# One register load of ten values per eight tiles on TensorE, and twelve read-back buffers

## The chip, the core and the metric

The kernel runs on one core of one Trainium2 chip. The metric is the device time of one execution in microseconds (us). TensorE (PE) multiplies and transposes, VectorE (DVE), ScalarE (ACT) and GpSimd (POOL) do the rest, and SyncE (SP) issues nearly all transfers. Each engine has a sequencer that works through the engine's program in order: in the rows its own work stands as PEldq, SPq, POOLq and so on, and that of the engine's datapath as PE, DVE, ACT, POOL. PEld is TensorE's load of weights, which overlaps its matmuls.

## The reference, cut to what matters

The reference is one transformer layer on 2048 tokens of 256 values: a windowed attention, then a mixture of experts with 16 experts, of which each token uses 4, and two shared experts. The part that the change touches is the last one:

```python
topk_weight, topk_idx = _route(hidden, gate_weight, bias)      # 4 of 16 experts for each token
g = jnp.einsum('th,nfh->ntf', hidden, gate_w)                  # h = 256, f = 128
u = jnp.einsum('th,nfh->ntf', hidden, up_w)
act = jax.nn.silu(g) * u
routed = jnp.einsum('ntf,nhf,tn->th', act, down_w, weight_matrix)
out = routed + _swiglu(hidden, sh_gate_w, sh_up_w, sh_down_w)
x = x + gb * out
```

The reference multiplies every token by every expert and weighs 12 of 16 with zero. The kernel computes the four that count.

## The kernel before

The attention and the routing run over 16 tiles of 128 tokens. Each token's row is scattered to DRAM once for each of its four experts, so that `z_dram` holds the tokens sorted by expert. A table of 80 tiles says for each tile of 128 sorted rows where it starts and which expert it belongs to. The table is a tensor in on-chip memory, `reg_row[row, lag, position]`: row 0 is the tile's start, row 1 the expert number times 512 (the place of its gate and up weights in `w_f`), row 2 the expert number times 256 (the place of its down weights), row 3 the expert. It is held in copies shifted by 0, 1 and 3 positions (the lag), since an engine works on tile t-1 or t-3 when it is at turn t.

The routed tiles are a software pipeline over the turns t, made by `ftiles`: eight turns written out, a hardware loop of nine rounds of eight turns (`Fori`, line 347), and four turns behind it. On TensorE one turn (`tiles`, lines 1527 to 1568) is: two transposes of tile t (line 1541), the gate and up products of tile t-1 (line 1551), one transpose of tile t-2 (line 1560), and the down product of tile t-3 (line 1567). ACT scales the transposed halves and takes the silu (lines 1167, 1175), DVE multiplies, copies and weighs (lines 959, 966, 973), POOL reads each row's weight and place and scatters the 128 results of the tile to `y_dram` by token (line 596), and SP loads the rows of tile t ahead (line 457).

The products of lines 1551 and 1567 read `w_f` at an address from a register. `registers` (line 385) loads eight entries of the table into eight registers by one TENSOR_LOAD instruction (line 387). TensorE does this twice for eight turns, ahead of turn 8m: row 1 at lag 1 for the eight gate and up places, row 2 at lag 3 for the eight down places. That is two TENSOR_LOADs ahead of the loop (line 1520, between `down(5)` and `finish(2, 0)`), two at the head of each of the nine rounds, and two behind the loop ahead of turn 80, 22 in all. SP and POOL each load their eight values for eight tiles by a TENSOR_LOAD of their own.

Behind the routed tiles SP waits until all 80 tiles are stored, and reads the results back, 128 tokens at a time: each token has four rows of 256 values that stand together in `y_dram`, so that a read-back is 128 x 1024 values, 512 KB. The read-backs use the space of the expert weights in `w_f`, which is free by then, as four buffers (`yc`). The first four are issued at once (line 464). Then SP waits for each token tile to be done (`s_c3`), issues its store to `out` (line 467) and, into the buffer that this sets free, the read-back four tiles later (line 470). DVE adds the four rows up and adds them to `x_all` by three instructions (`add_routed`, lines 981, 983 and 985). Between these it works for the last 512 tokens of the shared experts (lines 816, 823 and 828).

Of the kernel before, what the change touches and what calls it, by code (L numbers as in the profile page):

```python
# [19 lines left out]
P = 128  # L20
S = 2048
D = 256
KD = D // P
# [4 lines left out]
NT = S // P  # L28
# [8 lines left out]
NE, TOPK, NGRP, TOPG, EPG = 16, 4, 4, 2, 4  # L37
ROUTED_SCALE = 2.5
F = 128
# [9 lines left out]
FT = TOPK * S // P + NE  # L49
UN = 8  # L50
SKIP = 1.0e6
RBM = 4
BATCHES = [(0, 4), (4, 4), (8, 2), (10, 2), (12, 2), (14, 2)]
GU = KD * 2 * F
WCOLS = NF * GU + NF * D
WCH = WCOLS // NT
DOWN0 = NF * GU
# [9 lines left out]
C_SEG = C_BASE + NE  # L67
C_TOK = C_SEG + RBM * NE
C_P = C_TOK + NT
# [54 lines left out]
def build(nc, x, wqkv, wo, rms_w, gate_weight, bias, wbig, c, wmod, cf, cb, out):  # L124
    z_dram = nc.dram_tensor("tokens_by_expert", (ZROWS, ZW), F32, kind="Internal").ap()
    y_dram = nc.dram_tensor("results_by_token", (S * TOPK, D), F32, kind="Internal").ap()
    with ExitStack() as ctx:
# [31 lines left out]
        cum = sb("cum", [P, NT + 1, NE], BF16)  # L159
        key = sb("key", [P, RBM * NE])  # L160
        ktop = sb("ktop", [P, RBM, 8])
        idx = sb("idx", [P, NT, TOPK], I32)
# [3 lines left out]
        reg_row = sb("reg_row", [4, 4, P], I32)  # L166
# [120 lines left out]
        s_fw = sem("tile_weights_taken")  # L287
        s_fx = sem("tile_places_taken")
        s_fys = [sem(f"tile_stored{i}") for i in range(4)]
        s_yl = [sem(f"results_loaded{i}") for i in range(4)]  # L290
        s_c1 = sem("results_halved")
        s_c2 = sem("results_summed")
        s_c3 = sem("tokens_done")
# [12 lines left out]

        HW = RBM * NE
        r_bufs = sb("r_bufs", [P, 7 * HW])
        gtmp = sb("gtmp", [P, RBM * 28])
        r_ex = sb("r_ex", [P, 2, HW])  # L310
# [3 lines left out]
        BK_FT, BK_FG, BK_FA, BK_FY = 0, 4, 6, 2  # L314
# [9 lines left out]
        fsl, fa, fat = (tile_bufs[:, 512 + 256 * i:768 + 256 * i].rearrange("p (s t) -> p s t", s=2) for i in range(3))  # L324
        fy = scratch[:, 2048:3072].rearrange("p (s d) -> p s d", s=4)
        wsel = sb("wsel", [P, UN])
        isel = sb("isel", [P, UN], I32)
        yc = w_f[:, 0:4 * TOPK * D].rearrange("p (s n) -> p s n", s=4)

        MOD_STEPS, COPY_STEPS, WO_STEPS, COL_STEPS, SETUP_STEPS = 6, 9, 14, 19, 23  # L330
        ONES = 12
# [50 lines left out]

            return 32 * (n // 3 + 1) - (16 if n % 3 == 0 else 0)

        def registers(engine, row, lag, t, top):

            return nc.values_load_multi_w_load_instructions(
                reg_row[row:row + 1, lag, bass.ds(t.times(1), UN)], [engine], min_val=0, max_val=top,
                skip_runtime_bounds_check_because="the table of tiles holds no greater value")[1]

        @block.sync
        def _(sp):
# [67 lines left out]

            for i in range(4):
                sp.wait_ge(s_fys[i], 16 * FT // 4)
            for t in range(4):
                sp.dma_start(yc[:, t, :], y_dram[TOPK * P * t:TOPK * P * (t + 1), :].rearrange("(p k) d -> p (k d)", k=TOPK)).then_inc(s_yl[t], 16)
            for t in range(NT):
                sp.wait_ge(s_c3, t + 1)
                sp.dma_start(out[P * t:P * (t + 1), :], x_all[:, t, :]).then_inc(s_out, 16)
                if t + 4 < NT:
                    n = t + 4
                    sp.dma_start(yc[:, t % 4, :], y_dram[TOPK * P * n:TOPK * P * (n + 1), :].rearrange("(p k) d -> p (k d)", k=TOPK)).then_inc(s_yl[t % 4], 16)  # L470
            sp.wait_ge(s_out, 16 * NT)


# [131 lines left out]
        def _(dve):  # L605
# [370 lines left out]
            ftiles(dve, halves)  # L976

            def add_routed(t):
                y_ = yc[:, t % 4, :]
                dve.wait_ge(s_yl[t % 4], 16 * (t // 4) + 16)  # L980
                v.tensor_tensor(y_[:, 0:2 * D], y_[:, 0:2 * D], y_[:, 2 * D:4 * D], ALU.add).then_inc(s_c1, 1)  # L981
                dve.wait_ge(s_c1, t + 1)
                v.tensor_tensor(y_[:, 0:D], y_[:, 0:D], y_[:, D:2 * D], ALU.add).then_inc(s_c2, 1)
                dve.wait_ge(s_c2, t + 1)
                v.tensor_tensor(x_all[:, t, :], x_all[:, t, :], y_[:, 0:D], ALU.add).then_inc(s_c3, 1)
# [199 lines left out]
        def _(pe):  # L1185
            mm = nc.tensor.matmul
# [5 lines left out]
            for i in range(4):  # L1192
                for k in range(KD):
                    last = mm(banks[BK_A][:, M_AT + i:M_AT + i + 1], wmod_a[:, k, P * i:P * (i + 1)], silu_c[:, 1, k:k + 1],
                              start=(k == 0), stop=(k == KD - 1))
# [205 lines left out]
            def body(j):  # L1401
# [92 lines left out]
                if j == NT + 5:  # L1494
# [22 lines left out]
            down(5)  # L1517

            pe.wait_ge(s_reg, 3)
            offs = [registers(mybir.EngineType.PE, 1, 1, Tile(0, 0), (NE - 1) * GU),  # L1520
                    registers(mybir.EngineType.PE, 2, 3, Tile(0, 0), (NE - 1) * D)]
            finish(2, 0)
            finish(2, 1)
            pe.wait_ge(s_wgb, 8)
            pe.wait_ge(s_fin, 2 * NCA)

            def tiles(t, j):
                if j is None or j < FT:
                    if t.d % UN == 0 and j != 0:
                        offs[0] = registers(mybir.EngineType.PE, 1, 1, t, (NE - 1) * GU)  # L1530
                        offs[1] = registers(mybir.EngineType.PE, 2, 3, t, (NE - 1) * D)
                elif j == FT:
                    offs[0] = registers(mybir.EngineType.PE, 1, 1, t, (NE - 1) * GU)
                    offs[1] = registers(mybir.EngineType.PE, 2, 3, t, (NE - 1) * D)
                if flive(j, 0):
                    i = t.d % 2
                    pe.wait_ge(s_zl[t.d % UN], turn(t, UN, 16, 16))
                    if fafter(j, 2):
                        pe.wait_ge(s_fh1, t.times(1, -1))
                    for k in range(KD):  # L1540
                        last = tr(banks[BK_FT + i][:, P * k:P * (k + 1)], xt[:, t.d % UN, P * k:P * (k + 1)], ident)  # L1541
                    last.then_inc(s_ft, 1)
                if flive(j, 1):
                    u = t + (-1)
                    i = u.d % 2
                    pe.wait_ge(s_fh0, u.times(1, 1))
                    pe.wait_ge(s_fh1, u.times(1, 1))
                    if fafter(j, 3):
                        pe.wait_ge(s_fa, u.times(1, -1))
                    for k in range(KD):  # L1550
                        last = mm(banks[BK_FG + i][:, 0:2 * F], ht[:, i, k, :],  # L1551
                                  w_f[:, bass.ds(offs[0][t.d % UN] + (2 * GU + 2 * F * k), 2 * F)], start=(k == 0), stop=(k == KD - 1))
                    last.then_inc(s_fg, 1)
                if flive(j, 2):
                    u = t + (-2)
                    i = u.d % 2
                    pe.wait_ge(s_fa, u.times(1, 1))
                    if fafter(j, 4):
                        pe.wait_ge(s_fatr, u.times(1, -1))
                    tr(banks[BK_FA + i][:, 0:P], fa[:, i, :], ident).then_inc(s_fat, 1)  # L1560
                if flive(j, 3):
                    u = t + (-3)
                    i = u.d % 2
                    pe.wait_ge(s_fatr, u.times(1, 1))
                    if fafter(j, 5):
                        pe.wait_ge(s_fyr, u.times(1, -1))
                    mm(banks[BK_FY + i][:, 0:D], fat[:, i, :], w_f[:, bass.ds(offs[1][t.d % UN] + (DOWN0 + 2 * D), D)],  # L1567
                       start=True, stop=True).then_inc(s_fy, 1)

            ftiles(pe, tiles)  # L1570
# [86 lines left out]
```

## Time and profile before

| | us |
|---|---|
| median of 3 runs | 450.8 (450.76 to 451.14) |
| the profiled execution's own time | 451.23 |
| its span, first to last instruction | 449.4 |
| TensorE busy | 365.7 (81% of the span) |
| VectorE, ScalarE, GpSimd busy | 265.0, 227.7, 237.5 |

```profile
PE   1889899998899998869797689899999989999300
DVE  3327866569877989652665424454444544453886
ACT  1133577776667675542732246566556655561100
POOL 1113124565357756877777317776768577773000
PEclk9999999999999999985888969999999999999655
DMA  8833520000012211222126734544455454502995
```

Each digit is the busy share of one fortieth of the span (11.2 us) in tenths, PEclk is the granted TensorE clock in tenths of full speed, and DMA the mean busy share of the 16 DMA engines. Three stages can be told apart: attention and routing with the shared experts of the first 1536 tokens in the slices up to the 23rd, the routed tiles from there to the 36th, and the read-back in the last four.

### The profile page before, as it was taken

The numbers are of one execution on the slowest core, as the hardware profiler recorded it, in microseconds if no ns is written. First come the engines' busy times: TensorE is split into PE (matmuls) and PEld (weight loads), VectorE is DVE, ScalarE is ACT, GpSimd is POOL, SyncE is SP. The second block draws the span as 40 slices with busy tenths as digits, with TensorE's granted clock in tenths as the row PEclk, the third lists the DMA queues.
The fourth block names the chain that finished last, engine by engine and source line by source line (L and its number), as shares of the span: only waits on it lengthen the run. The fifth ranks groups of instructions, "written<-read, shape, count | busy, mean of one in ns | idle before, by whom it ended". The sixth has DMA issues, their size and how long they took to land.

```text
span 449.4 us, 10429 instructions
## 1 busy us (share of the span) xinstructions
PE 365.7 (81%) x2750; PEld 269.6 (60%) x2751; DVE 265.0 (59%) x878; ACT 227.7 (51%) x580; POOL 237.5 (53%) x420
## 2 busy tenths in 40 slices
PE   1889899998899998869797689899999989999300
PEld 1776566665566665436575477778777877776200
DVE  3327866569877989652665424454444544453886
ACT  1133577776667675542732246566556655561100
POOL 1113124565357756877777317776768577773000
PEclk9999999999999999985888969999999999999655
DMA  8833520000012211222126734544455454502995
GB/s 264 310 134 106 173 62 20 22 23 29 13 42 74 76 59 60 89 93 79 69 104 217 234 102 139 163 150 133 134 153 160 126 155 148 161 12 72 311 340 210
DMA packets 35239, 56.44 MB, mean 126 GB/s; under 512 B 6969, under 2 KB 26240, under 8 KB 35200
## 3 DMA queue, kind: packets, MB, share of 16 engines
q1 hardware_dynamic: 28288, 38.13, 26.9%
q0 software_dynamic: 6912, 17.84, 11.0%
q8 instruction: 18, 0.29, 0.3%
q14 instruction: 21, 0.17, 0.1%
HBM read 32.36 MB, written 24.53 MB: 127 GB/s over the span
## 4 chain that ended last, share of the span: by engine, by line
PE 61%; DVE 12%; issue 8%; ACT 8%; POOL 5%; DMA 4%; SPq 1%; POOLq 0%; DVEq 0%; ACTq 0%
PE bank L1551 16%; PE bank L1567 8%; PE bank L1541 4%; PE bank L1257 4%; PE bank L1381 4%; PE bank L1297 3%; POOL tokens_by_expert L567 3%; ACT scratch L1117 3%; PE bank L1282 2%; DMA w_f<-results_by_token 2%; PE bank L1560 2%; DVE w_f L981 2%; PE bank L1305 2%; PE bank L1413 2%; ACT ot L1135 2%
## 5 line engine op out<-in xcount | busy, mean ns | idle before, releaser
L596 POOL DMA_INDIRECT results_by_token<-scratch,isel x80 | 78.6, 982 | 49.1 <-DVE scratch L973 27.3
L1167 ACT ACTIVATE qt<-bank,mod_cols 128x128 f32<-128x128 f32 x160 | 64.5, 454 | 52.3 <-PE bank L1541 52.1
L1551 PE MATMUL bank<-w_f,qt 128*128 x320 | 85.6, 391 | 1.2 <-ACT qt L1167 0.7
L567 POOL DMA_INDIRECT tokens_by_expert<-zrow,idx x64 | 63.6, 994 | 18.2 <-issue 16.5
L959 DVE TENSOR_TENSOR qt<-qt,bank 128x128 f32<-128x128 f32 x80 | 23.0, 288 | 78.2 <-ACT qt L1175 78.2
L1551 PEld LDWEIGHTS bank<-w_f,qt 128*128 128x128 f32 x320 | 55.9, 195 | 7.6 <-issue 2.2
L1567 PE MATMUL bank<-w_f,qt 128*128 x160 | 47.9, 382 | 0.0
L692 DVE TENSOR_REDUCE mx<-bank 128x4 f32<-128x512 f32 x64 | 39.7, 682 | 8.0 <-PE bank L1257 7.6
L535 POOL TENSOR_TENSOR qk_s<-scratch 128x320 f32<-128x320 f32 x16 | 14.4, 897 | 55.8 <-DVE scratch L875 55.7
L1541 PE MATMUL bank<-cf_s,xt 128*128 128x128 f32 x160 | 31.7, 282 | 10.1 <-issue 10.1
L508 POOL TENSOR_TENSOR pw_out<-pw_in,cf_s 128x3 f32<-128x3 f32 x21 | 18.8, 896 | 39.3 <-issue 19.0
L973 DVE TENSOR_SCALAR scratch<-bank,wsel 128x256 f32<-128x256 f32 x80 | 38.0, 474 | 0.4 <-PE bank L1567 0.3
L1541 PEld LDWEIGHTS bank<-cf_s,xt 128*128 128x128 f32 x160 | 22.2, 144 | 21.1 <-issue 14.3
L1117 ACT ACTIVATE scratch<-bank 128x512 f32<-128x512 f32 x64 | 32.2, 574 | 2.5 <-PE bank L1282 2.4
L1567 PEld LDWEIGHTS bank<-w_f,qt 128*128 128x128 f32 x160 | 24.2, 191 | 6.3 <-issue 0.3
L1175 ACT ACTIVATE qt<-bank 128x128 f32<-128x128 f32 x80 | 22.2, 278 | 10.6 <-PE bank L1551 6.8
L1074 ACT ACTIVATE ht_a<-bank,mod_a 128x128 f32<-128x128 f32 x32 | 12.9, 454 | 27.5 <-PE bank L1434 27.5
L1381 PE MATMUL bank<-wqkv_s,ht_a 128*128 128x384 f32 x64 | 25.6, 526 | 0.3 <-DVE pw_in L881 0.3
L1297 PE MATMUL bank<-scratch,vv 128*32 128x256 f32 x256 | 18.0, 399 | 8.7 <-DVE x_all L901 4.6
L1231 PE MATMUL bank<-cb_s 64*64 64x512 bf16 x240 | 22.3, 402 | 1.9 <-DVE mx L692 1.4
L966 DVE COPY qt<-bank 128x128 f32<-128x128 f32 x80 | 22.6, 283 | 0.0
L1560 PE MATMUL bank<-cf_s,qt 128*128 128x128 f32 x80 | 22.0, 275 | 0.1
(194 smaller groups left out, 739.7 us busy)
## 6 DMA issues: line engine op xcount, KB each, us to landing
xt<-tokens_by_expert SPq DMA_DIRECT2D x80, 144.0 KB, 2.2
w_f<-results_by_token SPq DMA_DIRECT2D x16, 512.0 KB, 5.3
w_f<-in_wbig SPq DMA_DIRECT2D x16, 432.0 KB, 5.2
tokens_by_expert<-zpad SPq DMA_DIRECT2D x17, 144.0 KB, 2.5
x_all<-in_x SPq DMA_DIRECT2D x16, 128.0 KB, 3.1
out<-x_all SPq DMA_DIRECT2D x16, 128.0 KB, 3.7
results_by_token<-scratch,isel POOLq DMA_INDIRECT x80
scratch<-in_wmod SPq DMA_DIRECT2D x2, 512.0 KB, 6.4
```

Source lines behind the costliest of these rows:

```text
L567: g.indirect_dma_start(out=z_dram, out_offset=bass.IndirectOffsetOnAxis(ap=idx[:, n, k:k + 1], axis=0), in_=zrow[:, n, :], in_offset=None) ...
L596: g.indirect_dma_start(out=y_dram, out_offset=bass.IndirectOffsetOnAxis(ap=isel[:, i:i + 1], axis=0), in_=fy[:, i % 4, :], in_offset=None, ...
L692: v.tensor_reduce(mx[:, NKV * g_:NKV * (g_ + 1)], banks[g_][:].rearrange("p (c k) -> p c k", k=P), AX.X, ALU.max).then_inc(s_mxr, 1)
L973: v.tensor_scalar(fy[:, u.d % 4, :], banks[BK_FY + u.d % 2][:, 0:D], wsel[:, u.d % UN:u.d % UN + 1], None, ALU.mult).then_inc(s_fyr, 1)
L1117: a.activation(pt[g_], banks[g_][:], ACT.Exp, scale=SCALE).then_inc(s_ex, 1)
L1167: a.activation(ht[:, i, k, :], banks[BK_FT + i][:, P * k:P * (k + 1)], ACT.Identity, bias=mod_cols[:, k:k + 1], scale=mod_cols[:, 2 + k:3 ...
L1297: last = mm(to[:, :, BLK * b2:BLK * (b2 + 1)], vv[:, n % 3, 1 - b2, g_, :], pt[g_][:, D * b2:D * (b2 + 1)], start=True, stop=True)
L1381: last = mm(banks[BK_B][:, 0:QKV], ht_a[:, n % 2, k, :], wqkv_s[:, k, :], start=(k == 0), stop=(k == KD - 1))
L1541: last = tr(banks[BK_FT + i][:, P * k:P * (k + 1)], xt[:, t.d % UN, P * k:P * (k + 1)], ident)
L1551: last = mm(banks[BK_FG + i][:, 0:2 * F], ht[:, i, k, :], w_f[:, bass.ds(offs[0][t.d % UN] + (2 * GU + 2 * F * k), 2 * F)], start=(k == 0) ...
L1560: tr(banks[BK_FA + i][:, 0:P], fa[:, i, :], ident).then_inc(s_fat, 1)
L1567: mm(banks[BK_FY + i][:, 0:D], fat[:, i, :], w_f[:, bass.ds(offs[1][t.d % UN] + (DOWN0 + 2 * D), D)], start=True, stop=True).then_inc(s_fy, 1)
```

## The change

There are two edits, which touch different stages.

On TensorE one TENSOR_LOAD of ten values stands in place of two of eight. It reads row 2 at lag 3 only, at positions t to t+9. Turn d (0 to 7) takes its down place from value d, and from value d+2 the place of tile t-1, which is multiplied by two in the address, as a gate and up place is twice a down place. There are 11 of these loads in place of 22. No engine's other instructions change their order in this stage.

At the read-back there are twelve buffers (`NB`) with a semaphore each in place of four. The first twelve read-backs are issued at once, and read-back t+12 after the store of tile t.

```diff
+NB = 12
-        yc = w_f[:, 0:4 * TOPK * D].rearrange("p (s n) -> p s n", s=4)
+        yc = w_f[:, 0:NB * TOPK * D].rearrange("p (s n) -> p s n", s=NB)
-        def registers(engine, row, lag, t, top):
+        def registers(engine, row, lag, t, top, count=UN):
             return nc.values_load_multi_w_load_instructions(
-                reg_row[row:row + 1, lag, bass.ds(t.times(1), UN)], [engine], ...
+                reg_row[row:row + 1, lag, bass.ds(t.times(1), count)], [engine], ...
 # SP
-            for t in range(4):
+            for t in range(NB):
                 sp.dma_start(yc[:, t, :], y_dram[...]).then_inc(s_yl[t], 16)
             for t in range(NT):
                 sp.wait_ge(s_c3, t + 1)
                 sp.dma_start(out[P * t:P * (t + 1), :], x_all[:, t, :]).then_inc(s_out, 16)
-                if t + 4 < NT:
+                if t + NB < NT:
 # DVE
-                dve.wait_ge(s_yl[t % 4], 16 * (t // 4) + 16)
+                dve.wait_ge(s_yl[t % NB], 16 * (t // NB) + 16)
 # TensorE
-            offs = [registers(mybir.EngineType.PE, 1, 1, Tile(0, 0), (NE - 1) * GU),
-                    registers(mybir.EngineType.PE, 2, 3, Tile(0, 0), (NE - 1) * D)]
+            offs = [registers(mybir.EngineType.PE, 2, 3, Tile(0, 0), (NE - 1) * D, UN + 2)]
             def tiles(t, j):
-                if j is None or j < FT:
-                    if t.d % UN == 0 and j != 0:
-                        offs[0] = registers(mybir.EngineType.PE, 1, 1, t, (NE - 1) * GU)
-                        offs[1] = registers(mybir.EngineType.PE, 2, 3, t, (NE - 1) * D)
-                elif j == FT:
-                    offs[0] = registers(mybir.EngineType.PE, 1, 1, t, (NE - 1) * GU)
-                    offs[1] = registers(mybir.EngineType.PE, 2, 3, t, (NE - 1) * D)
+                if t.d % UN == 0 and j != 0:
+                    offs[0] = registers(mybir.EngineType.PE, 2, 3, t, (NE - 1) * D, UN + 2)
+                downs, ups = offs[0][t.d % UN], offs[0][t.d % UN + 2]
-                                  w_f[:, bass.ds(offs[0][t.d % UN] + (2 * GU + 2 * F * k), 2 * F)], ...
+                                  w_f[:, bass.ds(ups * 2 + (2 * GU + 2 * F * k), 2 * F)], ...
-                    mm(..., w_f[:, bass.ds(offs[1][t.d % UN] + (DOWN0 + 2 * D), D)], ...
+                    mm(..., w_f[:, bass.ds(downs + (DOWN0 + 2 * D), D)], ...
```

At the head of a round of the loop TensorE's instructions stand so before the change (ISA is a fused group of register operations; line 1541 is the first transpose of turn 8m, line 1551 a gate and up product):

```order
L1567 MATMUL bank<-w_f,qt 128x256
L347 UNCONDITIONAL_BRANCH
L347 ISA
L387 TENSOR_LOAD reg_row
L387 ISA
L387 TENSOR_LOAD reg_row
L1537 ISA
L1539 REGISTER_ALU
L1541 MATMUL bank<-cf_s,xt 128x128 x2
L1549 REGISTER_ALU
L1551 ISA
L1551 MATMUL bank<-w_f,qt 128x256
```

and so with it (its lines are four lower here, and one higher ahead of `registers`):

```order
L1563 MATMUL bank<-w_f,qt 128x256
L348 UNCONDITIONAL_BRANCH
L348 ISA
L388 TENSOR_LOAD reg_row
L1533 ISA
L1535 REGISTER_ALU
L1537 MATMUL bank<-cf_s,xt 128x128 x2
L1545 REGISTER_ALU
L1547 ISA
L1547 MATMUL bank<-w_f,qt 128x256
```

One TENSOR_LOAD and the fused group that computed its address are gone. The fused group ahead of a gate and up product stays one instruction; the first of the two for each tile holds one register operation more, the multiplication by two.

On SP the end of the program stands so before the change, from the first read-back on:

```order
L464 DMA w_f<-results_by_token 128x1024 x4
L467 DMA out<-x_all 128x256
L470 DMA w_f<-results_by_token 128x1024
L467 DMA out<-x_all 128x256
L470 DMA w_f<-results_by_token 128x1024
L467 DMA out<-x_all 128x256
L470 DMA w_f<-results_by_token 128x1024
L467 DMA out<-x_all 128x256
L470 DMA w_f<-results_by_token 128x1024
```

and so with it:

```order
L465 DMA w_f<-results_by_token 128x1024 x12
L468 DMA out<-x_all 128x256
L471 DMA w_f<-results_by_token 128x1024
L468 DMA out<-x_all 128x256
L471 DMA w_f<-results_by_token 128x1024
L468 DMA out<-x_all 128x256
L471 DMA w_f<-results_by_token 128x1024
L468 DMA out<-x_all 128x256
L471 DMA w_f<-results_by_token 128x1024
L468 DMA out<-x_all 128x256 x12
```

Eight read-backs have moved ahead of the first store, where each stood behind the store of a finished tile; four still do.

## Rows read from the trace of the kernel before

**Rows 1.** The page's chain that ended last, shares by engine.
```profile
PE 61%; DVE 12%; issue 8%; ACT 8%; POOL 5%; DMA 4%; SPq 1%; POOLq 0%; DVEq 0%; ACTq 0%
```

**Rows 2.** By stage: PE, PEld, DVE, ACT, POOL busy us; clock, DMA share, GB/s.
```profile
262.00:404.00 142.00, 132.33 (x702) 107.96 (x701) 68.22 (x234) 84.90 (x235) 97.64 (x226) 0.99 0.44 133
404.00:412.00 8.00, 7.08 (x28) 4.98 (x29) 3.04 (x8) 0.88 (x3) 4.36 (x5) 1.00 0.02 0
412.00:449.40 37.40, 8.57 (x29) 5.70 (x27) 27.19 (x53) 3.13 (x5) 0.00 (x0) 0.60 0.80 280
```

**Rows 3.** The chain in order of time, 302 to 318 us: start, us, what.
```profile
302.67 1.10 issue
...
305.99 0.86 PE bank L1551 x4
...
307.61 0.87 PE bank L1551 x4
...
317.16 0.97 issue
```

**Rows 4.** Line 387, all engines: duration ns min/median/max, first and last start us.
```profile
L387 PEldq TENSOR_LOAD <-reg_row x22: 586/596/839, 253.1 to 403.3; - x22
L387 POOLq TENSOR_LOAD <-reg_row x10: 567/742/1655, 248.9 to 388.9; - x10
L387 SPq TENSOR_LOAD <-reg_row x10: 522/526/534, 253.3 to 375.3; - x10
L387 PEldq FUSED_REGOPS  x9: 46/46/46, 273.5 to 389.2; - x9
```

**Rows 5.** Line 387 at one loop head, 316 to 320 us.
```profile
L387 PEldq TENSOR_LOAD <-reg_row x2: 589/592/595, 316.5 to 317.2; - x2
```

**Rows 6.** Line 436, SP's load of sixteen values.
```profile
L436 SPq TENSOR_LOAD <-tbi x1: 1449/1449/1449, 239.9 to 239.9; - x1
```

**Rows 7.** PE by time: start, us, instruction [idle before it]; first head, loop's end.
```profile
274.65 0.43 PE L1541 MATMUL bank<-cf_s,xt 128*128 128x128 f32 x2 [0.86 <-issue]
...
403.02 0.60 PE L1567 MATMUL bank<-w_f,qt 128*128 x2
404.20 1.13 PE L1551 MATMUL bank<-w_f,qt 128*128 x4 [0.58 <-DVE qt L959]
```

**Rows 8.** Lines 1551 and 1549: TensorE's sequencer ahead of a gate and up product.
```profile
L1551 PEldq FUSED_REGOPS  x160: 46/46/51, 260.6 to 404.2; - x160
...
L1549 PEldq EVENT_SEMAPHORE  x69: 51/404/527, 263.6 to 404.0; - x69
```

**Rows 9.** DVE by time in the read-back: first instruction of some token tiles, and line 828.
```profile
415.96 0.69 DVE L981 TENSOR_TENSOR w_f<-w_f 128x512 f32<-128x512 f32 x1 [2.61 <-DMA w_f<-results_by_token]
...
424.03 0.69 DVE L981 TENSOR_TENSOR w_f<-w_f 128x512 f32<-128x512 f32 x1
...
425.55 0.68 DVE L981 TENSOR_TENSOR w_f<-w_f 128x512 f32<-128x512 f32 x1
...
427.33 0.69 DVE L981 TENSOR_TENSOR w_f<-w_f 128x512 f32<-128x512 f32 x1 [0.18 <-DMA w_f<-results_by_token]
...
429.83 0.69 DVE L981 TENSOR_TENSOR w_f<-w_f 128x512 f32<-128x512 f32 x1 [0.88 <-DMA w_f<-results_by_token]
...
432.09 0.69 DVE L981 TENSOR_TENSOR w_f<-w_f 128x512 f32<-128x512 f32 x1 [0.66 <-DMA w_f<-results_by_token]
...
438.44 0.68 DVE L828 TENSOR_TENSOR x_all<-bank,x_all 128x512 f32<-128x512 f32 x1
...
441.12 0.69 DVE L981 TENSOR_TENSOR w_f<-w_f 128x512 f32<-128x512 f32 x1
```

**Rows 10.** Line 464, the first four read-backs: issue ns, and us to landing.
```profile
L464 SPq DMA_DIRECT2D w_f<-results_by_token x4: 331/428/440, 412.1 to 413.4; - x4
...
DMA to landing us min/median/max: 3.8/5.2/6.6
```

**Rows 11.** Busy time in two microseconds of read-backs alone, columns as in rows 2.
```profile
414.00:416.00 2.00, 1.44 (x7) 0.83 (x5) 0.04 (x1) 0.00 (x0) 0.00 (x0) 1.00 1.00 373
```

More of the change, by code:

```diff
@@ L289, in build @@
         s_fys = [sem(f"tile_stored{i}") for i in range(4)]
-        s_yl = [sem(f"results_loaded{i}") for i in range(4)]
+        s_yl = [sem(f"results_loaded{i}") for i in range(NB)]
         s_c1 = sem("results_halved")
@@ L383, in shifts @@
             return 32 * (n // 3 + 1) - (16 if n % 3 == 0 else 0)
-        def registers(engine, row, lag, t, top):
+        def registers(engine, row, lag, t, top, count=UN):
             return nc.values_load_multi_w_load_instructions(
-                reg_row[row:row + 1, lag, bass.ds(t.times(1), UN)], [engine], min_val=0, max_val=top,
+                reg_row[row:row + 1, lag, bass.ds(t.times(1), count)], [engine], min_val=0, max_val=top,
                 skip_runtime_bounds_check_because="the table of tiles holds no greater value")[1]
@@ L467, in _ @@
                 sp.dma_start(out[P * t:P * (t + 1), :], x_all[:, t, :]).then_inc(s_out, 16)
-                if t + 4 < NT:
-                    n = t + 4
-                    sp.dma_start(yc[:, t % 4, :], y_dram[TOPK * P * n:TOPK * P * (n + 1), :].rearrange("(p k) d -> p (k d)", k=TOPK)).then_inc(s_yl[t % 4], 16)
+                if t + NB < NT:
+                    n = t + NB
+                    sp.dma_start(yc[:, t % NB, :], y_dram[TOPK * P * n:TOPK * P * (n + 1), :].rearrange("(p k) d -> p (k d)", k=TOPK)).then_inc(s_yl[t % NB], 16)
             sp.wait_ge(s_out, 16 * NT)
@@ L978, in add_routed @@
             def add_routed(t):
-                y_ = yc[:, t % 4, :]
-                dve.wait_ge(s_yl[t % 4], 16 * (t // 4) + 16)
+                y_ = yc[:, t % NB, :]
+                dve.wait_ge(s_yl[t % NB], 16 * (t // NB) + 16)
                 v.tensor_tensor(y_[:, 0:2 * D], y_[:, 0:2 * D], y_[:, 2 * D:4 * D], ALU.add).then_inc(s_c1, 1)
@@ L1551, in tiles @@
                         last = mm(banks[BK_FG + i][:, 0:2 * F], ht[:, i, k, :],
-                                  w_f[:, bass.ds(offs[0][t.d % UN] + (2 * GU + 2 * F * k), 2 * F)], start=(k == 0), stop=(k == KD - 1))
+                                  w_f[:, bass.ds(ups * 2 + (2 * GU + 2 * F * k), 2 * F)], start=(k == 0), stop=(k == KD - 1))
                     last.then_inc(s_fg, 1)
@@ L1566, in tiles @@
                         pe.wait_ge(s_fyr, u.times(1, -1))
-                    mm(banks[BK_FY + i][:, 0:D], fat[:, i, :], w_f[:, bass.ds(offs[1][t.d % UN] + (DOWN0 + 2 * D), D)],
+                    mm(banks[BK_FY + i][:, 0:D], fat[:, i, :], w_f[:, bass.ds(downs + (DOWN0 + 2 * D), D)],
                        start=True, stop=True).then_inc(s_fy, 1)
```

## The prediction

> **What bounds the kernel now.** I read the shares of the chain of waits first: TensorE's own work is 61% of it and time in which an engine waited for nothing visible, "issue", 8% [rows 1]. Then I cut the span into the two stages that the change touches. In the routed tiles TensorE is busy 132.3 of 142 us, and no other engine above 98 [rows 2]: TensorE is the bound, and what it idles there is on the path. In the read-back the transfers are busy 80% of 37.4 us and DVE 27.2 of it [rows 2]; those two share the bound.
>
> The chain in order of time shows TensorE's idle. A turn takes 1.62 us, from the gate and up products at 305.99 to those at 307.61, with no gap. Once in eight turns stands a piece of "issue", 1.10 us at 302.67 and 0.97 us at 317.16 [rows 3]: the head of the loop's round. From one to the other it is 14.49 us, and eight turns are 13.0, so a head costs about 1.5 us, the idle and a slower restart. In that gap TensorE's sequencer executes the loads of the table: 22 TENSOR_LOADs, median 596 ns, 586 to 839 [rows 4]. At the head of 316 us they take 589 and 595 ns and start at 316.5 and 317.2 [rows 5], so that the second ends at 317.8.
>
> **The change part by part: the register loads.** Three places lose one load each time: ahead of the loop (once), at the nine heads, and behind the loop (once).
>
> Ahead of the loop I count nothing: the loads start at 253.1 [rows 4], behind the issue of `down(5)`, and what follows them waits for ACT's scaling of that product.
>
> At a head the second load and the fused group ahead of it go. The first load ends at 317.1, the second at 317.8 [rows 5]: 0.595 for the load, 0.046 for the group [rows 4] and the steps between, 0.69 in all. All of it is exposed as long as the gap is longer than that. The shortest gap of the nine is 0.86 us [rows 7], so a piece of idle stays at each head, and the restart stays as slow as it is. What is late next is the sequencer's rest of the head: branch, one load, two register operations.
>
> Behind the loop, ahead of turn 80, the same pair stands. The two down products of turn 79 start at 403.02, and the array is free some 0.43 us later (half of the 0.87 that four such take in rows 3), at 403.46; the next products start at 404.20 [rows 7]. The gap is 0.74 us, so 0.69 fits here too. Behind it hangs a chain of single steps of the last tile to its store and the first read-back, so it shifts whole. That makes ten places.
>
> What is added: two more values in each load that stays, and one multiplication in the first fused group of each tile. The multiplication is in a sequencer that waits for a semaphore ahead of a product, 404 ns at the median [rows 8], so it is hidden in a running turn; at a head some 0.01 us may show, since a group of three operations takes 46 ns [rows 8]. The price of ten values is nowhere in the trace. From below it is no dearer than eight: +0. From above, SP's load of sixteen took 1449 ns and its loads of eight 526 [rows 4, 6]: 115 ns a value, +0.23 for two. If the price went by the number of values alone, 596 / 8 x 2 = 0.15. I take 0.15, which lies between: the only row of sixteen [rows 6] is a single one from a stretch with scattering under way, but it speaks against a flat price. So a place gives 0.69 - 0.15 - 0.01 = 0.53, ten give 5.3 us; with the ends, 0.45 to 0.69, 4.5 to 6.9 us.
>
> The row of eight is where the Trainium skill can be weighed. Its page "DMA: Bandwidth & Descriptors", section "Latency and other measured facts", gives a TENSOR_LOAD a floor of about 600 ns; the trace's 596 for eight values agrees with that as a price of the instruction. Its page "Runtime: NRT & Kernel Launch", section "Instruction fetch mechanics", says about 200 ns a register even in bulk (of loads from HBM); by that eight would take 1.6 us, which the trace contradicts with 596 ns; two eights at 3.2 us and a ten at 2.0 would free 1.2 us a place, more than the 0.86 us of idle that rows 7 show, so about 8.6 us in ten. By the floor alone the price would be flat, which is the first rival's outcome.
>
> **The read-back.** DVE takes a token tile in 425.55 - 424.03 = 1.52 us where its data is there [rows 9]. The tiles 0 to 5 run at that pace, with the shared experts' work between. Then it starves: tile 5 starts at 425.55, tile 6 at 427.33, tile 7 at 429.83, tile 8 at 432.09, and line 828, behind tile 11, at 438.44 [rows 9]. From tile 5 to line 828 are seven tiles: 12.89 us, where 7 x 1.52 = 10.64 would do. So 2.25 us is what four buffers cost: a buffer is free only once its tile is summed, and the read-back into it then has other read-backs and stores ahead of it in the queue.
>
> With twelve buffers the tiles 4 to 11 wait for no buffer. Are they there in time? The first read-back lands 3.8 us after its issue at 412.1, the fourth 6.6 us after 413.4 [rows 10], that is 415.9 and 420.0, 1.37 us apart; 0.524 MB at the 373 GB/s of rows 11 is 1.41. Tile 5 lands at 415.9 + 5 x 1.41 = 423.0 and is wanted at 425.55; tile 11 lands at 431.4 and is wanted at 425.55 + 6 x 1.52 = 434.7. DVE is slower than the transfers, so the lead grows. SP issues twelve read-backs in 12 x 0.43 = 5.2 us [rows 10], until 417.3; the first store is wanted some 1.6 us after 415.96, at 417.6, so it isn't held up. What is pushed back are stores: they now stand behind the read-backs in SP's one queue. Nobody waits for them but the program's end. The transfers are 0.80 x 37.4 = 29.9 us of work [rows 2]; run without a break from 413.1 they end at 443.0, about 1.5 us earlier without the last four stores. The last read-back, number 15, stands ahead of some eight of those stores, and is wanted by DVE at 441.12 + 3 x 1.52 - 2.25 = 443.4. It will be there, with 2 us or more to spare. Behind line 828 everything is as before, so the whole 2.25 us is given to the end. From below I take 0.8 (if mixing read-backs and stores lowers the rate), from above 2.3.
>
> **Sum.** 5.3 + 2.25 = 7.55 us. The profiled execution took 451.23 and its span is 449.4; it stands 0.43 above the median of the runs, 450.8. 451.23 - 7.55 = 443.7, and at the median 443.2 us. With the ends: 450.8 - 9.2 = 441.6 to 450.8 - 5.3 = 445.5.
>
> **Rivals.**
> 1. The load's price is flat: ten values take what eight do. For it: no row of TensorE separates a fixed part from a part for each value, and 596 may be fixed whole [rows 4, 5]. Against: the sixteen at 1449 ns [rows 6]. 450.8 - 6.8 - 2.25 = 441.7 us.
> 2. The read-back gives nothing. The transfers are near saturation there, and twelve in flight may make early ones land later, so that DVE waits at tiles 1 to 3 for what it saves at 6 to 8, or the stores may drain behind the last sum. For it: 0.80 share over the stage, 1.00 at its start [rows 2, 11]. Against: the first of four in flight landed in 3.8 us, the fourth in 6.6 [rows 10], which is one after another. 450.8 - 5.3 = 445.5 us.
> 3. Half of the heads' gain is lost to another wait, on ACT's or DVE's side of the pipeline, which now catch up in the gap. For it: POOL is busy 97.6 of 142 us [rows 2], and its scatters trail. Against: no engine but TensorE is near its limit there. 450.8 - 2.65 - 2.25 = 445.9 us.
> 4. Slower: the price has a step beyond eight values. If ten cost as sixteen do, scaled to TensorE, it is 596 x 1449 / 526 = 1.64 us, 1.05 more than eight. A head then loses 1.05 + 0.01 - 0.69 = 0.37 us and ten lose 3.7: 450.8 + 3.7 - 2.25 = 452.2 us. It decides at a load of 0.596 + 0.69 + 0.22, about 1.5 us. For it: the price from eight to sixteen rises by 2.75, more than in proportion. Against: that one row is from a busy stretch, and a POOL load of eight in that stretch took up to 1655 ns [rows 4].
>
> **How the numbers follow.** The forecast has 0.55, flat price 0.18, no gain at the read-back 0.12, half the heads' gain 0.10, the step 0.05. The predicted time is 443.2 us. The range is 441.3 to 446.2: it takes in the first three rivals with a little for the measurement and leaves out the fourth and some mixtures. Within 0.2% (0.9 us, about what a measurement of this kernel can tell) lie only mixtures of a costly load and no gain at the read-back: 0.02. Faster 0.94, slower 0.04.
>
> **What would show it.** At the heads: eleven TENSOR_LOADs on TensorE near 745 ns (596 if flat, 830 by the slope, 1.6 us with a step), and "issue" ahead of the first transpose of a round down by about 0.53 us, to 0.4 to 0.7. The distance between heads should fall from 14.4 or 14.5 to about 13.9 us. In the read-back: no wait of DVE for a read-back but the first, token tiles 1.52 us apart, landing times of the first twelve growing to some 14 us, and stores that land late in the middle and within 2 us at the end. A wait of DVE at tiles 1 to 3, or at 12 to 15, would show the second part wrong; an unchanged distance between heads with less "issue" would show the first part wrong.

## The result, and the profile after

The changed kernel takes 447.2 us (median of 5 runs, 446.79 to 449.21), the kernel before on the same chip 451.1 us (5 runs, 450.76 to 453.13). The ratio is 0.9914, 95% interval 0.9886 to 0.9943: 3.9 us faster, with an interval of about 2.6 to 5.1 us. The forecast was 443.2 us and its range ended at 441.3 and 446.2. The sign was right, half of the gain is missing.

| | before | after |
|---|---|---|
| median of 5 runs, same chip | 451.14 | 447.21 |
| the profiled execution's own time | 451.23 | 449.21 |
| its span | 449.4 | 447.4 |
| distance of two loop heads, mean of 8 | 14.44 | 14.28 |
| first sum of the read-back to line 828 (after: 829) | 22.48 | 20.23 |

The profiled execution of after is the slowest of its five, so its span falls by 2.0 us where the medians fall by 3.9. The columns of these rows are those of [rows 2]. The first stretch is ahead of everything that was changed, and the row behind it is the same stretch in the kernel before:

```profile
180.00:240.00 60.00, 49.38 (x307) 32.38 (x305) 31.90 (x143) 27.28 (x60) 42.79 (x55) 0.77 0.23 83
```

```profile
180.00:240.00 60.00, 48.45 (x316) 32.33 (x315) 34.54 (x154) 27.84 (x61) 45.18 (x57) 0.82 0.25 89
```

The routed tiles and the read-back, with the change:

```profile
262.00:404.00 142.00, 133.65 (x708) 108.90 (x708) 67.79 (x233) 86.41 (x239) 97.40 (x228) 0.98 0.45 136
412.00:447.40 35.40, 8.89 (x31) 5.94 (x29) 26.96 (x54) 3.13 (x5) 0.00 (x0) 0.62 0.77 296
```

From 180 to 240 us the granted clock was 0.77 of full speed, 0.82 in the profiled execution of before, and the routed tiles begin 3.0 us later (first transposes at 262.12 us, before at 259.09). In the other kernels of this study that start lay between 258.4 and 262.5 us, whatever was changed behind it. So absolute times of two traces are not to be subtracted here; distances inside a stage are.

**The heads.** From the chain of waits in order of time (start, us, what), the pieces of "issue" at two of the nine heads; then TensorE's loads and the loop's counter at each head's end (duration ns min/median/max, first and last start us):

```profile
289.84 0.89 issue
...
304.13 0.86 issue
```

```profile
L388 PEldq TENSOR_LOAD <-reg_row x11: 1096/1258/1339, 255.7 to 403.1; - x11
L348 PEldq ALU_OP  x9: 32/32/32, 288.7 to 402.9; - x9
```

Eleven loads of ten values take 1258 ns at the median; I had expected 745. Two of eight took 596 each at the median [rows 4], but one of a pair often took longer: the first, which stands right behind the loop's jump, took 714 to 839 ns at four of the nine heads, and at the first head the second took 775. So the nine pairs come to 1.29 us a pair. One instruction replaces two and takes nearly the same time. From the first head to the last, eight rounds, it is (402.9 - 288.7) / 8 = 14.28 us; in the kernel before the same counter ran from 286.9 to 402.4 us, 14.44. A head gives 0.16 us, not 0.53. The place behind the loop, ahead of turn 80, gives as little: the last down products ahead of it and the next gate and up products start 1.04 us apart (403.48 and 404.52), before 1.18 us [rows 7].

**The read-back.** DVE's instructions by time (start, us, instruction, idle before it), the first sums of token tiles 0 and 6, and line 829; then the issues of the twelve read-backs (duration ns min/median/max, first and last start us) with their time to landing:

```profile
416.19 0.69 DVE L982 TENSOR_TENSOR w_f<-w_f 128x512 f32<-128x512 f32 x1 [2.51 <-DMA w_f<-results_by_token]
...
425.78 0.69 DVE L982 TENSOR_TENSOR w_f<-w_f 128x512 f32<-128x512 f32 x1
...
436.42 0.68 DVE L829 TENSOR_TENSOR x_all<-bank,x_all 128x512 f32<-128x512 f32 x1
```

```profile
L465 SPq DMA_DIRECT2D w_f<-results_by_token x12: 332/453/510, 412.4 to 417.8; - x12
...
DMA to landing us min/median/max: 3.8/8.2/12.4
```

Only the first sum waits for a transfer; the waits of 0.18, 0.88 and 0.66 us of [rows 9] and those between them are gone. First sum to line 829 is 20.23 us, before 22.48 [rows 9]: 2.25 us, the term as it was forecast. The transfers still land one behind another, as with four buffers [rows 10]: 3.8 us from issue to landing at the least, and 12.4 at the most.

The two parts add up: 10 x 0.16 + 2.25 = 3.85 us, and 3.9 are measured (2.6 to 5.1). The forecast gain was 7.55 us. What is missing, 3.7 us, is all at the ten places of the register loads, 10 x (0.53 - 0.16).

### The profile page after: what moved, and what is told of

Read it like the earlier page. It is cut to its first block, busy times and chain, and to the rows that moved or that the text cites. A ratio compares the mean times of both kernels' runs of the same rounds, so it can differ in the third digit from the quotient of the medians.

```text
span 447.4 us, 10409 instructions
## 1 busy us (share of the span) xinstructions
PE 368.0 (82%) x2750; PEld 270.1 (60%) x2751; DVE 264.1 (59%) x878; ACT 227.6 (51%) x580; POOL 237.0 (53%) x420
## 4 chain that ended last, share of the span: by engine, by line
PE 62%; DVE 15%; ACT 8%; issue 8%; POOL 3%; DMA 2%; SPq 1%; POOLq 0%; DVEq 0%; ACTq 0%
PE bank L1547 16%; PE bank L1563 8%; PE bank L1537 4%; PE bank L1298 4%; PE bank L1258 4%; PE bank L1382 4%; ACT scratch L1118 3%; PE bank L1283 3%; PE bank L1414 2%; DVE w_f L982 2%; PE bank L1556 2%; ACT ot L1136 2%; DVE mx L693 2%; DVE w_f L984 2%; DVE x_all L986 1%
## 5 line engine op out<-in xcount | busy, mean ns | idle before, releaser
L1298 PE MATMUL bank<-scratch,vv 128*32 128x256 f32 x256 | 18.9, 414 | 7.8 <-DVE x_all L902 4.9
```

The source lines that it names most:

```text
L1298: last = mm(to[:, :, BLK * b2:BLK * (b2 + 1)], vv[:, n % 3, 1 - b2, g_, :], pt[g_][:, D * b2:D * (b2 + 1)], start=True, stop=True)
```

## The experiments

The theory after the result: a load's price has a rule that a price for each value (115 ns from [rows 6]) misses, and ten values fall badly in it. The rivals: the load itself is as cheap as thought but is held up at the loop's head by something else there (the jump, the traffic), or the load has gained its 0.53 us and another wait has taken it back. The ratios below are each against the kernel before, run on the same chip.

### What a load costs, by itself

45 loads at the end of TensorE's program, three of each form, each followed by a small matmul at an address from the last value loaded; the rest is the kernel before.

```diff
             finish(3, 1)
+            for _ in range(3):        # 15 such groups
+                use(price(reg_row[3:4, 3, at:at + n], [mybir.EngineType.PE], ...))
```

> The kernel before with 45 more register loads on TensorE at its end, three of each of fifteen forms, each followed by a product of 16 columns at the last register's address; its time is no matter. Step theory (a load goes in pieces of eight values): 1 to 8 values about 0.6 us or less, 9, 10, 12 and 16 values all about 1.2 us, wherever they start. Boundary theory (the price goes by aligned groups of eight entries that are touched): eight values from entry 4 or entry 1 cost as much as ten, about 1.2 us, and sixteen from entry 0 the same. Per-value theory: 75 to 115 ns more for each value, ten at 0.75 to 0.85 us, sixteen at 1.2 to 1.5 us. Traffic theory (ten values are dear only in the routed stage, where the other engines work): ten values alone take no more than 0.85 us.

By line in the order of the program (duration ns min/median/max, first and last start us). The forms, start and count, are (0,1) (0,2) (0,4) (0,6) (0,7) (0,8) (4,8) (1,8) (0,9) (0,10) (6,10) (0,12) (4,12) (0,16) (8,16):

```profile
L1587 PEldq TENSOR_LOAD <-reg_row x3: 299/303/461, 440.3 to 441.5; - x3
L1589 PEldq TENSOR_LOAD <-reg_row x3: 532/534/539, 442.0 to 443.4; - x3
L1591 PEldq TENSOR_LOAD <-reg_row x3: 333/334/483, 444.1 to 445.3; - x3
L1593 PEldq TENSOR_LOAD <-reg_row x3: 816/1044/1057, 445.8 to 448.2; - x3
L1595 PEldq TENSOR_LOAD <-reg_row x3: 1057/1061/1146, 449.2 to 451.8; - x3
L1597 PEldq TENSOR_LOAD <-reg_row x3: 586/593/594, 453.0 to 454.6; - x3
L1599 PEldq TENSOR_LOAD <-reg_row x3: 587/587/588, 455.3 to 457.0; - x3
L1601 PEldq TENSOR_LOAD <-reg_row x3: 1933/1940/1943, 457.8 to 462.0; - x3
L1603 PEldq TENSOR_LOAD <-reg_row x3: 841/852/854, 464.2 to 466.2; - x3
L1605 PEldq TENSOR_LOAD <-reg_row x3: 1076/1087/1087, 467.2 to 469.8; - x3
L1607 PEldq TENSOR_LOAD <-reg_row x3: 2401/2412/2412, 471.0 to 476.2; - x3
L1609 PEldq TENSOR_LOAD <-reg_row x3: 845/859/860, 478.8 to 480.9; - x3
L1611 PEldq TENSOR_LOAD <-reg_row x3: 847/847/847, 481.9 to 483.9; - x3
L1613 PEldq TENSOR_LOAD <-reg_row x3: 1100/1103/1103, 484.9 to 487.5; - x3
L1615 PEldq TENSOR_LOAD <-reg_row x3: 1100/1100/1101, 488.8 to 491.3; - x3
```

The price does not grow evenly with the count. From a start that is a multiple of four, 4, 8, 12 and 16 values take 334, 593, 859 and 1103 ns: some 256 ns for each four and 78 beside. What is left over behind the fours is paid singly, some 240 to 260 ns each: 7 values take 1061 (334 + 3 x 242), 9 take 852 (593 + 259), 10 take 1087 (593 + 2 x 247). Beside the 78, one value alone takes 225 and two take 228 each. So ten are dearer than twelve, and two (534) dearer than four. From a start that is no multiple of four every value is paid singly, also those that would make up an aligned four: eight take 1940 ns, ten 2412, 241 to 243 each. Six values (median 1044, least 816) fit the rule only at their least. The price of two more values than eight is 494 ns, and the forecast had 150, with 230 as its upper end. So most of the loss is in the load itself; the rival that something else at the head holds it up keeps at most the 0.17 us by which the load is longer there (1258 against 1087).

### Each edit by itself

The twelve buffers with the two loads of eight (the same ahead of the loop; the product then takes its place from `offs[0]` without the factor of two):

```diff
-                    offs[0] = registers(mybir.EngineType.PE, 2, 3, t, (NE - 1) * D, UN + 2)
+                    offs[0] = registers(mybir.EngineType.PE, 1, 1, t, (NE - 1) * GU)
+                    offs[1] = registers(mybir.EngineType.PE, 2, 3, t, (NE - 1) * D)
...
```

> The twelve read-back buffers alone, with the two loads of eight as before. If the two edits are independent and the read-back gives what the trace of the changed kernel shows (2.25 us from the first sum to line 828), this is 2.2 us faster than before, ratio 0.995, and 1.6 us slower than the changed kernel. If the gain of the changed kernel, 3.9 us at the median, came mainly from elsewhere, it would be some 3 us or more or under 1 us.

The load of ten values with four buffers:

```diff
-NB = 12
+NB = 4
```

> The single load of ten values alone, with four read-back buffers. If a ten-value load costs 1.26 us in place of 0.69 + 0.60 us for the pair, a loop head is 0.1 to 0.2 us shorter and the kernel 1.5 us faster than before, ratio 0.9965, with the loop heads 14.26 us apart. If the register load had given what was forecast it would be 5.3 us, ratio 0.988; if the heads of the changed kernel were shorter only by chance, no difference.

The buffers alone: 448.73 against 451.6 us, ratio 0.995 (0.9923 to 0.9976), and the first sum to line 829 takes 20.24 us. The load alone: 449.33 against 451.6 us, ratio 0.9953 (0.9929 to 0.9976, without one of its twelve runs, which took 1186.8 us for a reason that no trace shows); its loads have a median of 1296 ns, its heads are (400.8 - 286.2) / 8 = 14.33 us apart and its read-back takes 22.35 us. So the stages are independent, as the two ratios multiplied (0.9903) and the changed kernel's 0.9914 say, and each edit's effect is where the change puts it. The times alone would not part 1.6 from 2.25 us; the distances in the traces do.

### Ten values or twelve

If the rule holds in the loop, two more values must make the kernel faster. In the first kernel the gate and up place is taken from value d + 4 in place of d + 2, so that part of the tiles are multiplied by another expert's weights; the second has d + 2. Their instructions are the same. The load ahead of the loop has twelve values too.

```diff
-                    offs[0] = registers(mybir.EngineType.PE, 2, 3, t, (NE - 1) * D, UN + 2)
+                    offs[0] = registers(mybir.EngineType.PE, 2, 3, t, (NE - 1) * D, UN + 4)
```

> The changed kernel with twelve values in the load in place of ten; the last two are not used. Theory from the price list (groups of four at 256 ns where the first value's place is a multiple of four, each value left over by itself at some 250 ns): the load falls from 1.26 to 0.86 to 1.0 us in the routed stage, a head is 0.25 to 0.4 us shorter, ten are 2.5 to 4 us, and the kernel comes to 443.5 to 444.8 where the changed one took 447.2. Rival, that the price only counts values or steps at eight: the load takes 1.26 us or more and nothing is gained, or 1 us is lost. Rival, that a shorter load is not given to the span: the load is shorter and the heads stay 14.28 us apart.

> The load of twelve values ahead of the transposes again, with the gate and up places taken from the value two on, as in the changed kernel (in the run twelve they were taken from the value four on, so that some tiles were multiplied by another expert's weights). The length of the load does not depend on which value is used: about 1.04 us, heads 14.05 us apart, 2.3 us less than the changed kernel in ten places. If the value used mattered for the time, the heads would stand elsewhere than 14.05.

The first took 445.36 against 452.1 us, ratio 0.986 (0.9826 to 0.9894); the second 445.0 against 450.7, ratio 0.9884 (0.9856 to 0.9911). Beside the second ran the changed kernel once more:

> The changed kernel once more, on the same chip as the runs beside it: 0.991 of the kernel before, heads 14.28 us apart, its eleven loads at 1.26 us.

It took 447.6 us, ratio 0.9933 (0.9911 to 0.9954), with loads of 1272 ns and heads 14.29 us apart. In the kernel with twelve values:

```profile
L388 PEldq TENSOR_LOAD <-reg_row x11: 878/1036/1077, 252.4 to 398.5; - x11
L348 PEldq ALU_OP  x9: 32/32/32, 285.8 to 398.2; - x9
```

The load is 236 ns shorter than with ten in the same position (1272 - 1036), and the heads are (398.2 - 285.8) / 8 = 14.05 us apart, 0.24 less than in the changed kernel beside it. So what a load is shortened by at the head goes into the distance whole, and the rival that another wait takes it back falls for these 0.24 us.

### A start that is no multiple of four

Ten values from the copy with lag 1, starting at 8m - 2. They are the same ten numbers.

```diff
-                    offs[0] = registers(mybir.EngineType.PE, 2, 3, t, (NE - 1) * D, UN + 2)
+                    offs[0] = registers(mybir.EngineType.PE, 2, 1, t + (-2), (NE - 1) * D, UN + 2)
```

> The changed kernel with the same ten numbers loaded from the copy of the table at lag 1, from place 8m - 2 on in place of 8m, in the loop and behind it. Same values, same products; only the start of the load is no multiple of four. Theory from the price list (a start that is no multiple of four costs every value by itself): the load takes 2.4 us or a little more in place of 1.26, each of ten heads is about 1.15 us longer, the heads 15.4 us apart, and the kernel 11 to 13 us slower than the changed one, 458 to 460. Rival, that the load costs more in the loop than alone because of the traffic there and not because of its form: 1.26 us as now, no difference.

475.34 against 450.7 us, ratio 1.0536 (1.0499 to 1.0573), 27.7 us above the changed kernel. The loads take 2764 ns at the median, 1.49 us more than from an aligned start in the kernel that ran beside it. But the heads are 17.1 us apart, 2.8 more. The rest follows the idle. TensorE by time at a head (start, us, instruction, idle before it), and the busy time there with columns as in [rows 2]:

```profile
295.40 0.69 PE L1537 MATMUL bank<-cf_s,xt 128*128 128x128 f32 x2 [2.51 <-issue]
295.88 1.93 PE L1547 MATMUL bank<-w_f,qt 128*128 x4
```

```profile
289.00:291.00 2.00, 2.00 (x13) 1.72 (x12) 0.88 (x3) 1.40 (x5) 1.43 (x5) 1.00 0.62 201
...
292.90:295.40 2.50, 0.00 (x0) 0.00 (x1) 0.68 (x3) 0.00 (x0) 2.09 (x4) 0.95 0.42 137
295.40:297.40 2.00, 2.00 (x6) 1.68 (x7) 0.00 (x0) 0.81 (x2) 0.32 (x3) 0.50 0.25 75
297.40:299.40 2.00, 2.00 (x9) 1.52 (x9) 0.96 (x3) 0.63 (x2) 0.00 (x0) 0.71 0.21 65
```

After 2.51 us of idle the granted clock is 0.50, the level of 1.2 GHz, and then 0.71; the first four products take 1.93 us, 1.03 in a running turn. In the changed kernel the idle at a head is 0.89 us, and the clock stays at 1.00 behind it:

```profile
289.80:291.80 2.00, 1.11 (x6) 0.88 (x6) 0.72 (x3) 0.52 (x2) 1.56 (x4) 1.00 0.57 186
```

One head shows what the drop costs. There the idle is 2.37 us, and the granted clock stays at 1.00 behind it. TensorE by time at this head and at the next, and the busy time behind the first of them:

```profile
329.68 0.43 PE L1537 MATMUL bank<-cf_s,xt 128*128 128x128 f32 x2 [2.37 <-issue]
...
345.25 0.43 PE L1537 MATMUL bank<-cf_s,xt 128*128 128x128 f32 x2 [2.17 <-issue]
```

```profile
329.68:331.68 2.00, 2.00 (x11) 1.61 (x12) 0.02 (x1) 1.09 (x3) 0.51 (x3) 1.00 0.20 53
```

This round takes 345.25 - 329.68 = 15.57 us, near the 15.4 of the expectation; the two rounds before it, from transposes at 295.40 and 312.54 us with a clock of 0.50 behind them, take 17.14 each. So some 1.6 us of such a round is the lower clock, which the expectation had left out. What makes the clock stay up at this head, after an idle of nearly the same length, is not shown.

### The load behind the transposes, and three loads of four

A load of twelve behind the transposes of turn 0, so that it might lie beside ACT's scaling of them:

```diff
-                if t.d % UN == 0 and j != 0:
-                    offs[0] = registers(..., t, (NE - 1) * D, UN + 2)
                     last.then_inc(s_ft, 1)
+                if t.d % UN == 0 and j != 0:
+                    offs[0] = registers(..., t, (NE - 1) * D, UN + 4)
```

> The load of twelve, placed in the first turn of a round behind its two transposes and ahead of the wait for the scaled halves, in place of ahead of the transposes. TensorE's sequencer waits about 0.4 us there in a running turn, while the array still has products queued. If the load is exposed only because the sequencer has no lead at that point, a head is 0.4 to 0.9 us shorter than with the load of twelve in its old place (the heads 13.2 to 13.6 us apart) and the kernel another 3 to 6 us faster, 438 to 441. If the head's idle comes from the branch and the fetch behind it, not from the load, nothing changes against the load of twelve.

446.26 against 452.1 us, ratio 0.9873 (0.9837 to 0.9909), and heads (401.4 - 288.9) / 8 = 14.06 us apart: no better than twelve values ahead of the transposes, 14.05. Yet the chain of waits has no "issue" of 0.8 us at the heads any more. TensorE by time at one head, its load there, and ACT by time:

```profile
304.05 0.38 PE L1534 MATMUL bank<-cf_s,xt 128*128 128x128 f32 x2
305.21 1.13 PE L1547 MATMUL bank<-w_f,qt 128*128 x4 [0.77 <-ACT qt L1168]
```

```profile
L388 PEldq TENSOR_LOAD <-reg_row x1: 1080/1080/1080, 303.8 to 303.8; - x1
```

```profile
302.84 0.81 ACT L1168 ACTIVATE qt<-bank,mod_cols 128x128 f32<-128x128 f32 x2 [0.49 <-PE bank L1534]
304.55 0.81 ACT L1168 ACTIVATE qt<-bank,mod_cols 128x128 f32<-128x128 f32 x2 [0.56 <-PE bank L1534]
```

The profile puts the idle of 0.77 us ahead of line 1547 down to ACT. But that product multiplies the tile of the turn before, whose halves ACT had ready at 302.84 + 0.81 = 303.65; ACT's next pair ends at 305.36, after the product has begun. What ends at 303.8 + 1.08 = 304.88 is the load. It was moved past the two transposes of turn 0, which are done 0.38 us after 304.05, and has only those to lie beside: the gap has moved, not shrunk.

Three loads of four, behind the transposes of turns 0, 1 and 5, each ahead of the first turn that needs its values:

```diff
-                if t.d % UN == 0 and j != 0:
-                    offs[0] = registers(..., t, (NE - 1) * D, UN + 2)
                     last.then_inc(s_ft, 1)
+                d = t.d % UN
+                if d == 0 and j != 0:
+                    offs[0] = registers(..., t, (NE - 1) * D, 4)
+                elif d in (1, 5) and (j is None or j < FT):
+                    offs[d // 4 + 1] = registers(..., t + 3, (NE - 1) * D, 4)
+                downs = offs[d // 4][d % 4]
+                    ups = offs[(d + 2) // 4][(d + 2) % 4]
```

> Three loads of four values in place of the one of ten, each behind the transposes of a turn: values 0 to 3 in the first turn of a round, 4 to 7 in the second, 8 to 11 in the sixth. Each should take 0.33 to 0.45 us, and be hidden in the sequencer's wait of 0.4 us and its lead. Then the heads stand 13.1 to 13.4 us apart, eight turns of 1.63 us and what the branch still costs, and the kernel is 8 to 11 us faster than the changed one at the ten places, 437 to 440. If three loads cost more together than one hides, turns 2 and 6 of a round get longer than 1.63 us by some 0.3 us each, and it is no faster than the load of twelve placed late.

```profile
L388 PEldq TENSOR_LOAD <-reg_row x31: 328/333/581, 253.8 to 393.9; - x31
L348 PEldq ALU_OP  x9: 32/32/32, 286.5 to 393.6; - x9
```

TensorE by time at the head where the kernel with the load of twelve behind the transposes had its gap, and its busy time in the routed tiles:

```profile
300.94 0.38 PE L1534 MATMUL bank<-cf_s,xt 128*128 128x128 f32 x2
301.34 1.13 PE L1551 MATMUL bank<-w_f,qt 128*128 x4
```

```profile
262.00:400.00 138.00, 136.37 (x722) 112.39 (x721) 70.59 (x240) 85.06 (x236) 100.76 (x229) 0.98 0.45 138
```

438.41 against 452.1 us, ratio 0.9711 (0.9671 to 0.9751), 13.7 us below the kernel before (interval 11.3 to 14.9) and by far the best of the study. The heads are 13.39 us apart, with 8 x 1.62 = 12.96 for eight turns that run without a gap, and TensorE is busy 136.4 of 138 us. Nearly three times as many load instructions as in the changed kernel cost next to nothing: behind the transposes at 300.94 us the products follow 0.02 us after their end (301.34 - 301.32), where the load of 1080 ns in the same position left 0.77. The sum, 10 x (14.44 - 13.39) + 2.25 = 12.75 us, lies inside the interval.

### Eight buffers

```diff
-NB = 12
+NB = 8
```

> The changed kernel with eight read-back buffers in place of twelve. If four buffers starved DVE because a read-back was issued only 6 us before it was wanted, eight give each one about 12 us, more than the 8 to 11 us that the queue ahead of it takes, and the first sum to line 829 is 20.2 us as with twelve. If it needs all transfers ahead of the stores, DVE waits again at tiles 8 to 10 and the stretch is 0.5 to 2 us longer.

Eight buffers do what twelve do: the first sum is at 413.52 us and line 829 at 433.77, 20.25 us. The kernel took 446.59 us in its one run. Twelve have a side effect that costs nothing that shows here. SP's issue of the late read-backs is slow with up to twelve under way, and so are some of its issues of a store (up to 858 ns, with eight buffers 343); first the changed kernel, then that with eight buffers (duration ns min/median/max):

```profile
L471 SPq DMA_DIRECT2D w_f<-results_by_token x4: 437/896/1080, 418.7 to 425.3; - x4
```

```profile
L471 SPq DMA_DIRECT2D w_f<-results_by_token x8: 435/446/475, 415.6 to 428.2; - x8
```

## Why the prediction was wrong, and where it was right

**The step that fails is one term: "two more values in each load that stays".** I took 0.15 us, between 0 and 0.23. Alone it is 0.49 us (593 to 1087 ns), in the loop 0.66 (596 to 1258). With it the same sum gives 0.69 - 0.66 - 0.01 = 0.02 us a place; measured are 0.16. A second term was off by less and the other way: 0.69 for the load that goes was read at one pair, of 589 and 595 ns, and it is one of the shortest of the nine. Had I averaged the nine heads (1.29 us a pair), the removed load would have been 0.79, and 0.79 - 0.66 - 0.01 = 0.12.

Why the bound was wrong: I drew a straight line through eight and sixteen. Both are multiples of four, which on TensorE is the cheap form (593 and 1103 ns); the price between them is no line, and ten (1087) lies far above it. Besides, both rows were SP's, and its one load of sixteen took 1449 ns where TensorE's take 1103. The upper end came from interpolating, so it was no bound. A safer one was in the same trace: nothing there forbade that two more values cost as much as a whole load of eight. The 10 x 0.69 removed would then have stood against 10 x 0.60.

**The fourth rival** had the right kind, a price that is dearer beyond eight than in proportion, and the wrong shape: it had 1.64 us, a step, and a slower kernel. Ten values take 1.26 in the loop, and twelve take less. I gave it 0.05; its point of decision was a load of 1.5 us, and the real one stopped 0.24 below it. The third rival, half of the heads' gain lost to ACT or DVE, gives 445.9, nearer to the measured time than the forecast, but by a cause that the runs refute: with twelve values the whole 0.24 us of a shorter load arrives at each head, and with three loads of four the heads are 0.89 us closer than in the changed kernel (14.28 - 13.39), about the idle that stood there. The first, a flat price, falls by 593 against 1087 ns.

**The Trainium skill's two rules.** One, two and four values take 303, 534 and 334 ns in the rows of the loads by themselves, and eight 593. Its page "DMA: Bandwidth & Descriptors", section "Latency and other measured facts", puts the floor of a TENSOR_LOAD at about 600 ns; the trace disagrees, 303 ns for one value and 334 for four. Values that are paid singly take 225 to 259 ns each. Its page "Runtime: NRT & Kernel Launch", section "Instruction fetch mechanics", gives about 200 ns a register even in bulk, of loads from HBM; the trace, of loads from on-chip memory, comes near to it for such values alone, and has 64 ns a register inside a group of four. Here the agreement of eight values with the floor was chance: two groups of four happen to take 593 ns.

**Right, step by step.** Ahead of the loop nothing shows: TensorE's idle ahead of the first transposes is 0.83 us in both traces. The idle at each head did cover more than was removed, and ten places were exposed: the place behind the loop gained 0.14 us, much as the 0.16 of a head. The multiplication in the fused group costs nothing that shows: 53 ns at the median against 46 [rows 8],

```profile
L1547 PEldq FUSED_REGOPS  x160: 46/53/65, 263.8 to 404.6; - x160
```

and at a head that is within the 0.01 us allowed. The read-back is right in size and mechanism, and so the second rival falls: twelve in flight land one behind another, the stores drain in time. As marks to look for I had named loads of 745 ns, "issue" of 0.4 to 0.7 us and heads 13.9 us apart: the trace has 1258 ns, 0.83 to 0.96 at eight of the nine heads (0.65 at the first) and 14.28, all three on the side of a costly load. A fourth mark, an unchanged distance with less "issue", came true in the kernel with the load behind the transposes.

**What stays open.** The same load is slower in the loop than by itself: ten 1258 against 1087, twelve 1036 against 859, but eight 596 (median) against 593 and four 333 against 334. Single loads of the kept traces rule out the simple causes. Behind the loop, with a DMA share of 0.03, the load takes the price that it has by itself: 1096 ns for ten values, 878 for twelve. But ahead of the loop, where there is no jump, a fixed address and a DMA share of 0.01, ten take 1276 ns. And behind the transposes, so not right behind the jump, the eleven loads of twelve, nine of them in the loop, take 1059 at the median. So neither the traffic of the transfers, nor the jump, nor an address from a register is the whole cause, and it stays open.

## What to carry to other kernels

Read the registers (here TensorE's) in aligned groups of four: the number of values matters less than where they start and whether they fill their last group, and padding ten to twelve is a gain. A sequencer's load hurts only where it is longer than what its engine has still queued, so several short loads spread over the turns beat one long load at the loop's head. And a price read at two sizes bounds only these two: where a size between them carries the sum, take the upper end from the price of a whole further load, not from the line between them.

## What the runs showed of the hardware

A register load of TensorE costs 78 ns, some 256 ns for each four values from a start that is a multiple of four, and 225 to 259 ns for each value left over; from any other start every value costs 241 to 243 ns. A head with 2.51 us of idle is followed by a granted clock of 0.50, which costs some 1.6 us in that round; one with 0.89 us is not, nor was one of the heads with 2.37. The profile can name the wrong releaser: where the sequencer itself is late behind a load, idle time is put down to the semaphore that it looks at next, and only the end of the named instruction, 303.65 us against a start at 305.21, tells that it was long done.
